# Rows of the first norm: ScalarE with a shift and a scale, in place of two VectorE operations

**Profiler page.** The page is one execution under the profiler, slowest core; times in us unless marked ns, Lnnn a source line. Parts: engine busy times, 40 slices in busy tenths (PEclk is TensorE's granted clock), DMA queues, the critical chain, the costliest instruction groups (busy, mean ns, idle before and its releaser), DMA issues.

```text
span 1264.4 us, 37849 instructions
## 1 busy us (share of the span) xinstructions
PE 1163.7 (92%) x12272; PEld 966.0 (76%) x12273; DVE 884.5 (70%) x3019; ACT 582.1 (46%) x1191; POOL 442.9 (35%) x354
## 2 busy tenths in 40 slices
PE   6479999999999999993399999999999999999886
PEld 5357777777777777773288888888888888888764
DVE  6768888898989898977355666655566655566553
ACT  4246666666666666651133333333333333333332
POOL 0000005060606060626344444544444544444432
PEclk9779999999999999995599999999999999999999
DMA  8312233343434243211123223233223223223221
GB/s 272 113 56 82 88 88 89 88 90 89 91 90 92 89 91 99 52 42 27 51 44 45 44 49 50 46 50 47 45 46 50 47 49 50 45 43 50 43 32 25
DMA packets 78793, 84.65 MB, mean 67 GB/s; under 512 B 25856, under 2 KB 68928, under 8 KB 78560
## 3 DMA queue, kind: packets, MB, share of 16 engines
q1 hardware_dynamic: 51856, 52.83, 15.3%
q0 software_dynamic: 25024, 28.79, 14.6%
q10 hardware_dynamic: 1808, 1.64, 0.4%
HBM read 52.76 MB, written 30.37 MB: 66 GB/s over the span
## 4 chain that ended last, share of the span: by engine, by line
PE 42%; issue 3%; DMA 3%; DVE 2%; ACT 1%; POOL 1%; POOLq 0%; ACTq 0%; DVEq 0%
PE bY L1246 21%; PE bH L1263 19%; PE bX L1230 2%; DMA x<-xln_rows,from_id 1%; DMA out_rows<-y,to_id 1%; DVE act_hi L1333 1%; ACT act_f L1286 1%; DVE y L1345 0%; DVE act_lo L1334 0%; POOL out_rows L1195 0%; POOL x L1204 0%; POOLq L1119 0%; DVEq L1160 0%; DVE xT L1327 0%; ACTq L1286 0%
## 5 line engine op out<-in xcount | busy, mean ns | idle before, releaser
L1286 ACT ACTIVATE act_f<-bH,b 128x256 f32<-128x256 f32 (+1 forms) x472 | 190.1, 454 | 391.4 <-PE bH L1263 381.3
L1263 PE MATMUL bH<-xT,w_ffn_hi 128*128 128x256 bf16 (+1 forms) x1888 | 301.7, 266 | 5.8 <-issue 4.0
L872 POOL DMA_INDIRECT table_rows<-entry,slot_i x128 | 152.2, 1189 | 414.2 <-issue 209.1
L1195 POOL DMA_INDIRECT out_rows<-y,to_id x109 | 180.5, 1656 | 290.9 <-DVE y L1345 125.3
L1263 PE MATMUL bH<-xT,w_ffn_lo 128*128 128x256 bf16 (+1 forms) x944 | 249.7, 266 | 0.0
L1246 PE MATMUL bY<-w_ffn_hi,act_hi 128*128 x872 | 238.2, 273 | 4.1 <-DVE act_lo L1334 2.8
L1246 PE MATMUL bY<-w_ffn_hi,act_lo 128*128 x872 | 237.7, 273 | 0.0
L1246 PE MATMUL bY<-w_ffn_lo,act_hi 128*128 x872 | 237.7, 273 | 0.0
L1333 DVE CAST act_hi<-act_f 128x512 bf16<-128x512 f32 (+1 forms) x236 | 95.3, 404 | 187.4 <-ACT act_f L1286 187.1
L1263 PEld LDWEIGHTS bH<-xT,w_ffn_hi 128*128 x1888 | 174.6, 98 | 33.5 <-issue 8.3
L1334 DVE TENSOR_TENSOR act_lo<-act_f,act_hi 128x512 bf16<-128x512 f32 (+1 forms) x236 | 153.8, 652 | 8.1
(11 more groups left out here) (211 smaller groups left out, 2019.1 us busy)
## 6 DMA issues: line engine op xcount, KB each, us to landing
w_stage<-in_w_ffn SPq DMA_DIRECT2D x32, 512.0 KB, 4.5
out_rows<-h SPq DMA_DIRECT2D x32, 204.0 KB
xln_rows<-x SPq DMA_DIRECT2D x32, 204.0 KB
h<-in_txt SPq DMA_DIRECT2D x32, 154.0 KB
h_again<-in_txt SPq DMA_DIRECT2D x32, 154.0 KB
pat<-in_patches SPq DMA_DIRECT2D x12, 384.0 KB, 5.2
table_rows<-entry,slot_i POOLq DMA_INDIRECT x128, 2.9
x<-xln_rows,from_id POOLq DMA_INDIRECT x109, 2.8
```

The lines of the kernel that those rows point to most:

```text
L872: nc.gpsimd.indirect_dma_start(dram["table"], bass.IndirectOffsetOnAxis(ap=slot_i[0:N, b, i:i + 1], axis=0), entry[0:N, b, i, :], None).th ...
L1195: nc.gpsimd.indirect_dma_start(dram["out"], bass.IndirectOffsetOnAxis(ap=to_id[:, k % 2, h:h + 1], axis=0), y[:, k % 2, h], None, compute_ ...
L1263: mm = nc.tensor.matmul(bH[b][:, f * TILE:f * TILE + P * row_parts(u)], lhs, xT[:, at, p, kc, 0:P * row_parts(u)], start=i == 0, stop=i == ...
L1286: ins = nc.scalar.activation(act_f[:, 2 * b + f, cols], bH[b][:, f * TILE:f * TILE + P * row_parts(u)], ACT.Gelu, bias=m.b1[:, bass.ds(e * ...
```

**Old kernel.**

- median of 3 runs: 1269.55 us (1265.14 to 1274.51)
- the profiled execution: its own time: 1266.23 us
- the profiled execution: span: 1264.4 us
- busy share of the span: PE 92%, PEld 76%, DVE 70%, ACT 46%, POOL 35%
- mean granted TensorE clock: 0.963
- w_stage loads (L568): 32 of 512 KB, median 4.5 us from issue to landing
- ACT's cast of w_stage (L829), 100 to 500 us: 26, of which 9 waited for the DMA, 7.0 us in all
- x1 on DVE (L1094), 80 to 530 us: 58, 415 ns mean
- ACT's Identity of the same shape (L806), 80 to 530 us: 54, 590 ns mean

**Task.**

```python
h = concatenate([tokenise(x, W), txt], axis=1)              # [64, 102, 256]
h = h + attn(layernorm(h), Wq, Wk, Wv, gq, gk, Wo, bo, ln_w, ln_b)
h = h + ffn(layernorm(h), Wg, W1, b1, W2, b2)

def attn(x, ...):
    x_norm = (x - mean(x)) / sqrt(var(x) + 1e-5) * ln_w + ln_b
    q, k = l2norm(heads(x_norm @ Wq)), l2norm(heads(x_norm @ Wk))   # 16 heads of 16
    v = heads(x @ Wv)
    resonance = sigmoid((q @ k.T - 0.29514) * 15)
    modulation = resonance * (q @ gq)[:, None] * (k @ gk)[None, :]
    return merge(modulation @ v) @ Wo + bo

def ffn(x, ...):   # two experts of 8 for each row, 1024 wide, exact gelu, limited capacity
```

**Patch.** DVE no longer makes x1 in two operations (h less mean, times scale). It makes a small shift, minus mean times scale, in the place of the mean, and ACT makes x1 as scale times h plus shift, two operations of 102x256. ACT does this one slot later than DVE did, behind the copies of the first turned queries (keep_turned(0)). PE's transposes of x1 move behind the first scores of the slot. DVE waits for x1_ready before it overwrites the means. SP's list is as before, and so are its waits for x1_ready.

```diff
--- before.py
+++ after.py
@@ -514,7 +514,7 @@
         W = 2 * E
         rank_ps, count_ps = lambda n: bQK1[:, 0:PAIR * n * W], lambda n: bQK1[:, GB * W:(GB + 1) * W]
 
-        names = """x1_ready x1T_done x1T_hi x1T_lo qk_done v_done v_copied sq_ready inv_ready
+        names = """x1_shift_ready x1_ready x1T_done x1T_hi x1T_lo qk_done v_done v_copied sq_ready inv_ready
             qn_ready qkT_done qkT_ready score_done sig_ready gate_ready gate_q_ready x2_shift_ready vgate_ready
             col_done cg_ready c_ready wo_done h2_ready x2_ready xln_stored x2T_done x2T_ready lg_done
             lg_read masks_ready pos_done pos_read entry_ready w_hi_ready w_lo_ready dve_steps2
@@ -694,13 +694,13 @@
                     turn(0)
                 if has_p:
                     project_qk(0)
+                if has_a:
+                    scores(a, 0, 0)
                 if ok(1, SLOTS):
                     pe.wait_ge(q["x1_ready"], s)
                     if ok(ROUTE + 1, SLOTS):
                         pe.wait_ge(q["lg_read"], r)
                     transposes(x1, q["x1T_done"])
-                if has_a:
-                    scores(a, 0, 0)
                 if s in place_in:
                     first, n = place_in[s]
                     pe.wait_ge(q["masks_ready"], first + n)
@@ -794,6 +794,16 @@
                             act.wait_ge(q["inv_ready"], s)
                     nc.scalar.activation(qk_sq[0:N, b], bQK[b][0:N, :], ACT.Square).then_inc(q["sq_ready"], 1)
 
+                def keep_x1(b):
+                    n = s - 1
+                    if b == 0:
+                        act.wait_ge(q["x1_shift_ready"], n + 1)
+                        if late(n, 1):
+                            act.wait_ge(q["x1T_done"], n)
+                    ins = nc.scalar.activation(x1[0:N, b], h[0:N, n % 2, b], ACT.Identity, bias=mv[0:N, 0, b, 0:1], scale=ln_scale[0:N, b:b + 1])
+                    if b == PAIR - 1:
+                        ins.then_inc(q["x1_ready"], 1)
+
                 def keep_x2(b):
                     n = o - 1
                     if b == 0:
@@ -812,6 +822,9 @@
                     keep_gates(o, 1)
                 if has_a:
                     keep_turned(0)
+                if ok(1, SLOTS):
+                    keep_x1(0)
+                    keep_x1(1)
                 if has_p:
                     squares_of(0)
                 if ok(1, SLOTS):
@@ -1032,6 +1045,8 @@
                     sum_squares(0)
                 st.settle()
                 if ok(0, SLOTS):
+                    if late(s, 1):
+                        dve.wait_ge(q["x1_ready"], s)
                     for b in range(PAIR):
                         st.mark(v.bn_aggr(mv[0:N, 0, b], stats[0:N, 0, b]))
                 if has_o:
@@ -1078,6 +1093,10 @@
                 if ok(0, SLOTS):
                     st.mark(v.tensor_tensor(ln_undo[0:N, s % RING], now[:, NR2:NCOLS], squares[0:N, NR2:NCOLS], ALU.mult))
                     st.mark(v.tensor_tensor(ln_scale[0:N], now[:, NV1:NR2], now[:, NR2:NCOLS], ALU.mult))
+                if ok(0, SLOTS):
+                    st.settle()
+                    v.scalar_tensor_tensor(out=mv[0:N, 0, :, 0], in0=mv[0:N, 0, :, 0], scalar=-1.0, in1=ln_scale[0:N],
+                                           op0=ALU.mult, op1=ALU.mult).then_inc(q["x1_shift_ready"], 1)
                 if has_p:
                     normalise(0)
                 if has_r:
@@ -1086,13 +1105,6 @@
                     dve.wait_ge(q["lg_done"], r + 1)
                     at = slice(PAIR * ((k - ROUTE) % RING), PAIR * ((k - ROUTE) % RING + 1))
                     v.tensor_copy(logits[0:N, at], lg_ps[0:N, :].rearrange("n (b e) -> n b e", e=E)).then_inc(q["lg_read"], 1)
-                if ok(0, SLOTS):
-                    st.settle()
-                    if late(s, 1):
-                        dve.wait_ge(q["x1T_done"], s)
-                    for b in range(PAIR):
-                        ins = v.tensor_scalar(x1[0:N, b], h[0:N, s % 2, b], mv[0:N, 0, b, 0:1], ln_scale[0:N, b:b + 1], ALU.subtract, ALU.mult)
-                    ins.then_inc(q["x1_ready"], 1)
                 if has_p:
                     normalise(1)
```

**Predicted.** The prediction took TensorE to set the pace in the attention stage, its busy time filling 300 to 400 us. About 29 slots x 1.7 us gave 49 us more, nothing given back: 1318 us, range 1292 to 1348.

**After the run.** Slower: a run takes 5.1% more time than it did.

The changed kernel takes 1338.24 us (median of 6 runs, 1332.87 to 1341.72), against 1274.88 us of the kernel before in the same comparison (6 runs). The ratio is 1.0514, with a 95% interval of 1.0477 to 1.0551: 5% slower. The profiled executions span 1338.8 and 1264.4 us, 74.4 us apart, since the profiled run of before lies at the fast end of its runs.

What follows compares the result with a forecast made beforehand.

Steps and rivals of the forecast that it cites:

- the saved VectorE time is worth nothing: Attention stage: two VectorE operations less, 0.73 us a slot, shorten nothing while TensorE goes from one matmul to the next.
- ScalarE's two added operations and the moved transposes: Attention stage: ScalarE's own 1.08 us a slot and the moved transposes fit into ScalarE's gaps.
- a queue hands the delay on: SyncE's queue: w_stage's load stands behind the wait for the rows; issued near 295.6 us instead of 292.43, landing near 300.1.
- The way out that the forecast named: Later weight transfer lands in about 2.5 us, cast under 1 us late, time stays 1270 us; within 1%: chance 0.09.
- TensorE stands still 1.7 us a slot, 49 us in all: Attention stage: late cast delays sigmoid, squares and second turned queries, so TensorE waits 1.7 us in about 29 slots.
- the cast 2.5 us late: ScalarE's cast of the FFN weights starts some 2.5 us late; 0.61 us of idle precedes the squares, leaving about 1.7.
- the second turned queries: Attention stage: they come about 1.7 us late, and TensorE's scores at 301.86 us, already waiting for them, stand still.
- nothing else comes in: Whole kernel: the sum holds only the 49 us of TensorE standstill, with nothing given back.

**Why the prediction was right about the loss, and which of its terms were off.**

**Main cause.** SyncE issues the load of the next FFN weights behind its wait for the rows of the first norm. ScalarE makes those rows one slot later than VectorE did, so the load goes out some 3 us later, the cast of the weights waits for it (48.5 us in 23 casts between 100 and 560 us, before 7.0 us in 9), and the sigmoid behind the cast holds TensorE. From there the loss has two parts, read from the profiled executions, which lie 74.4 us apart: 28.2 us more in which TensorE stands still, and 46.2 us more in which it is busy with the same matmuls, at a lower clock. With SyncE's load put ahead of that wait and all else of the change kept, the kernel took 1263.28 us, 0.9984 of the kernel before. With SyncE's loads alone made late, and the rows still made by VectorE, it took 1356.81 to 1386.81 us in four runs, at least 1.073 of it. (The load of the input rows h was late in both runs, so it is the weights' load that counts.) So the late load is both enough for the loss and needed for it.

**That the saved VectorE time is worth nothing: right.** TensorE was busy 458 of 460 us in the attention stage before. VectorE lost 12.3 us of work and no slot became shorter; with the weights' load put ahead of the wait in both kernels, the changed one was still 0.4% the slower (1263.28 against 1257.78 us). The same two times bound what ScalarE's two added operations and the moved transposes cost by themselves, which the forecast put at nothing.

**That a queue hands the delay on: right.** The forecast put the rows at about 294.9 and the load at 295.6 us, 3.2 us later than before; in one slot of the changed kernel the load is issued 3.15 us behind the turned queries, where it had been 0.09 us in the slot before the change that the forecast was read from, so 3.06 us later. The way out that the forecast named, a late transfer that lands in 2.5 us, did not come: the median landing was 4.4 us, and none took less than 3.7.

**That TensorE stands still 1.7 us a slot, 49 us in all: too much.** TensorE's idle time grew by 28.2 us, 1.0 us for each of 29 slots. The forecast had the cast 2.5 us late and passed 1.7 us of that on. Measured, the casts of 100 to 560 us waited 1.9 us in the mean (48.5 us over 25). ScalarE comes to the cast later itself, as it makes the rows ahead of it: 5.83 us behind the turned queries in one slot, before 5.28. And in most slots the contexts stood still 0.90 us less than the cast had waited (3.11 us for 4.01, 0.93 for 1.83). Two casts whose transfer fell into a stretch of low clock did not wait at all. The first thing that TensorE waits for is not the second turned queries, as forecast, but the contexts ahead of them, which need the sigmoid.

**That nothing else comes in: wrong, and this was the larger part.** The forecast had no term for TensorE's clock. The same 12272 matmuls were busy 46.2 us longer. In the stretch from 100 to 560 us the mean granted clock was 0.90 in place of 1.00, in seven falls from 2.4 to 1.2 GHz. Over the whole profiled executions 1.2 GHz was granted for 186.3 us, before for 94.1, so 92 us more. In one slot TensorE stood still for 3.11 us, and the clock fell 1.5 us after it started again and came back some 10 us later; 32 matmuls of the contexts took 0.91 us ahead of the fall and 1.59 us in it. The Trainium skill, in "TensorE: Matmul & The Clock Gate", section "HAM oscillation — how this bites in real kernels", tells of a kernel with waits for a DMA after which the matmuls run at half rate, and counts half of the throttled time as the cost. The trace agrees with that count: half of 92 us is 46 us, an estimate by it, beside the 46.2 us of longer busy time. The forecast of 1318 us came near the 1338 us since one term was too large (49 for 28 us) and the other was missing (46 us): the way to the loss was right, but that the sum came so near was luck.

**What stays open.** That the standstill brings the clock down rests on order and dose: with no wait of the casts the clock stays at 1.00, with the load two thirds as late (1288.28 us) the stage's mean is 0.96, with the load as late as in the change 0.90. But in the changed kernel falls came behind standstills ahead of the contexts of 0.58 and 0.93 us and did not come behind others of 1.78 and 1.86 us, and twelve matmuls put into the gap changed the clock only from 0.90 to 0.93 and made the kernel no faster (1348.53 us). Which standstill brings a fall is not settled.

**What to carry to other kernels.**

When a producer moves to another engine or to a later slot, follow its semaphore to all who wait for it, the issue queues above all: an engine that issues transfers in one list delays every transfer behind the wait, also those that need nothing of the producer (here the weights, 3.06 us later). Put loads that depend on little ahead of loads that wait for much; here that order alone is worth 0.5% in the kernel before. And where TensorE is busy nearly all of a stage, price a new standstill above its own length: here the lower clock behind the standstills cost 46 us and the standstills themselves 28.

**What the hardware showed that was not expected.**

Waits of 37.7 us in all, spread over 25 casts, cost 1.7% of the time (in the kernel before with a load two thirds as late), and 48.5 us in 23 casts cost 5.1% (in the changed kernel), as the clock fell three times between 100 and 560 us in the one kernel and seven times in the other. The three longest waits of the cast in the changed kernel (4.92, 4.01 and 3.54 us) fell together with the routing's scatters: the transfer issued at 309.40 us took 6.7 us to land against a median of 4.4, and in this stretch of the changed kernel the DMA engines were busy 0.90 of the time but moved 32 GB/s:

```profile
310.00:312.00 2.00, 2.00 (x16) 1.41 (x16) 1.50 (x3) 2.00 (x4) 1.68 (x1) 1.00 0.90 32
...
334.00:336.00 2.00, 2.00 (x22) 1.47 (x20) 1.43 (x3) 1.66 (x3) 0.00 (x0) 1.00 0.95 311
```

The second row is nearly the same part of the next slot's transfer, where POOL issued no scatter: the same busy share, and 311 GB/s. That the scatters are what slowed the transfer was not tried.
